# Two of eight context head groups are taken two heads-pairs one after the other, and the order of all work is merged anew

## What was changed

The first context group of batch 0 and the last of batch 1 are each split into two teams of one pair. The half maxima of such a group are reordered: the two for the last 65 keys of both pairs come first, then the 12 of pair 0, then the 12 of pair 1, so that team 0 has its shift after 14 and team 1 after 26. A unit of a team takes two key tiles of its two heads, again 128x1024 in one exponential; the last has one tile (65 x 512). A team has 7 units, so a split group has 14 in place of 13, two shifts and two copies of the sums in place of one. The two tiles of a unit gather in separate rows of the PSUM bank and are added when the output is turned back to tokens. The order string is a new merge of all streams; six of the fourteen `z`, which in part stood in the first 80 us, are now behind the sum of the last expert output.

```diff
+APART = (("c", 0, 0), ("c", B - 1, HG - 1))
+def teams(side, b):
+    out = []
+    for g in range(HG):
+        out += [(g, 0, 1), (g, 1, 1)] if (side, b, g) in APART else [(g, 0, HPG // 2)]
+    return out
-def units(side):
-    return HG * (QT if side == "s" else KT)
+def units(side, b):
+    out = []
+    for n, (_, _, pairs) in enumerate(TEAMS[side, b]):
+        tiles, step = (QT if side == "s" else KT), (2 if pairs == 1 else 1)
+        out += [(n, tuple(range(k, min(k + step, tiles)))) for k in range(0, tiles, step)]
+    return out
+def half_maxima_of(b, g, team):
+    return KT + 1 if ("c", b, g) in APART and team[1] == 0 else 2 * KT
...
+        def bank_of_maxima(b, g, k):
+            return (k - 1) % KT if ("c", b, g) in APART else k
...  half_scores
-                for j in range(2):
-                    last = mm(slot_banks(n)[0:r, hd, j * S:(j + 1) * S], kx[b][own, 2 * hg + j, kt * P:kt * P + r],
-                              qx[b][own, 2 * hg + j, :], start=True, stop=True)
+                for k, (pair, kt) in enumerate((2 * g + first + j, kt) for j in range(npair) for kt in tiles):
+                    r = keys_in("c", kt)
+                    last = mm(slot_banks(n)[0:r, hd, k * S:(k + 1) * S], kx[b][own, pair, kt * P:kt * P + r],
+                              qx[b][own, pair, :], start=True, stop=True)
...  sums
+                for k, (j, kt) in enumerate((first + j, kt) for j in range(npair) for kt in tiles):
+                    r = keys_in(side, kt)
                     for hd in range(2):
-                        h = 2 * j + hd
-                        last = mm(o_ps[32 * h:32 * h + VC, q0:S], v[0:r, kt, hg * HPG + h, :],
-                                  p[0:r, hd, j * nq:(j + 1) * nq], start=(kt == 0), stop=(kt == per - 1))
+                        at = 32 * (2 * k + hd)
+                        last = mm(o_ps[at:at + VC, q0:S], v[0:r, kt, g * HPG + 2 * j + hd, :],
+                                  p[0:r, hd, k * nq:(k + 1) * nq], start=(tiles[0] == 0),
+                                  stop=(kt >= (QT if side == "s" else KT) - 2 // npair))
...
+        def to_tokens(op):
+                    if npair == HPG // 2:
+                        last = tr(bank(op)[:, at:at + P], src, ident[:])
+                    else:
+                        for k in range(2):
+                            last = mm(bank(op)[:, at:at + HROW], src, ident[:, HROW * k:HROW * (k + 1)],
+                                      start=(k == 0), stop=(k == 1))
...  the end of the order string
-xsutxwwsxysusx2xsuussssussussu22ssu2s2xxxx22xxxsw2ussussxxxussussuyssussuuzzu233wwh333h33hhh33jh333chjjhh33h3h
-c3jh3hh333jhjhhj3hhjhhhhjjhhhjhjjhhhhjjhooojooooooo
+xxxmwssussmmussuysmmmmsssuussusus2suxx2xxsstussusswwcxxxussssyuxuss22uxssussc2222uuuxxx2y33h333h3hz3hhj33zz333hh
+h3jhjh333hh33jj3hh3hjhhhj3hhjhhhhjjhjhhhjhhjhjjhooojooozzzzzzoooo
```

More of the change, by code:

```diff
@@ L80, with last_unit, ends_team @@
 ROW = {name: n for n, name in enumerate(RNAMES)}
-def units(side):
-    return HG * (QT if side == "s" else KT)
+APART = (("c", 0, 0), ("c", B - 1, HG - 1))
[4 more added lines that the diff above has]
+    return out
+TEAMS = {(side, b): teams(side, b) for side in "sc" for b in range(B)}
+def units(side, b):
[4 more added lines that the diff above has]
+    return out
+UNITS = {key: units(*key) for key in TEAMS}
+def last_unit(side, b, n):
+    return max(u for u, (team, _) in enumerate(UNITS[side, b]) if team == n)
+def ends_team(op):
+    name, side, b, u = op
+    return last_unit(side, b, UNITS[side, b][u][0]) == u
+def half_maxima_of(b, g, team):
+    return KT + 1 if ("c", b, g) in APART and team[1] == 0 else 2 * KT
 def chain(side, b):
@@ L110, in maxima @@
 def maxima(groups):
-    for side, b, g in groups:
+    for side, b, i in groups:
+        g, first, _ = TEAMS[side, b][i]
         if side == "c":
-            yield from (("half_max", side, b, 2 * KT * g + n) for n in range(2 * KT))
+            begin = half_maxima_of(b, g, TEAMS[side, b][i - 1]) if first else 0
+            yield from (("half_max", side, b, 2 * KT * g + n)
+                        for n in range(begin, half_maxima_of(b, g, TEAMS[side, b][i])))
         else:
             yield from (("max", side, b, 3 * (g // 2) + k) for k in ((1 + g % 2,) if g % 2 else (0, 1)))
-        yield ("shift", side, b, g)
+        yield ("shift", side, b, i)
 def experts():
@@ L125, in rows_of_shift @@
 def rows_of_shift(side, b, g):
-    twice = side == "s" or (b, g) == (B - 1, HG - 1)
+    twice = side == "s" or (b, g) == (B - 1, len(TEAMS[side, b]) - 1)
     return ("shift_rows2" if twice else "shift_rows", side, b, g)
 def streams():
-    groups = [(side, b, g) for side in "sc" for b in range(B) for g in range(HG)]
-    tiles = [(side, b, u) for side in "sc" for b in range(B) for u in range(units(side))]
+    groups = [(side, b, g) for side in "sc" for b in range(B) for g in range(len(TEAMS[side, b]))]
+    tiles = [(side, b, u) for side in "sc" for b in range(B) for u in range(len(UNITS[side, b]))]
     return dict(
@@ L166 @@
 ORDER = """
[L167 to L173, removed]
-xsutxwwsxysusx2xsuussssussussu22ssu2s2xxxx22xxxsw2ussussxxxussussuyssussuuzzu233wwh333h33hhh33jh333chjjhh33h3h
-c3jh3hh333jhjhhj3hhjhhhhjjhhhjhjjhhhhjjhooojooooooo
+aaavmibikmmkrrmmrrmmmkktvdtmtssmmssuuxxxxtssmuuymxmymqxssmxxduumymuuyt000t00t00ssmxs00xvmks0yxuummmqvmmxmsxmmu
+duytxxmmummssmmmksmummmuyxtmmmsssmmxyumssxxsmzz0mssmmmmuumxmdu11dmtexxmssssmmumkssmmuummxkdumssssmmyzzmxxumsss
+smmummssxxmummx1mmssssm1xxummtummxxssmmussyxmmxxsxsuxmmssummussmssmummuup1mmssvssmssmme11uxuummxxssmmu1mssmmss
+xmxutmssmuxxmssmmuummssssdyx1vvxxmmsseummuvmsssmmsuxx1msuxxmssxsmmxumummssssmmum1xssmumssmtumsmsuummmsxxsxuuym
+sssexxxxxmmxsumssxmumsxmsumssmumssssmmdxuumxmssmussmmummssssxmmuutssmmuummwxxswsmuysxxsmmsxxsexuxmmssumssmmexe
+eusmssswwmmumssmuumssmmxxuuxmmssssmmummss22xtuwwwm2ssmssmmuumssmmsusmmssummumssxwwxssxmmuummssmssmyuxxuxxxxxxm
+ssmmuumxxmssssmmummmssu2twssm2uussxm2xmmwwsszummxssssuyuuss2mmmssxusxxxsmmxu2mmswssms2uumxxxss22tuussxxmssm2mu
+xxxmwssussmmussuysmmmmsssuussus2suxx2xxsstussusswwcxxxussssyuxuss22uxssussc2222uuuxxx2y33h333h3hz3hhj33zz333hh
+h3jhjh333hh33jj3hh3hjhhhj3hhjhhhhjjhjhhhjhhjhjjhooojooozzzzzzoooo
 """
@@ L274, in decoder_layer @@
         m_part = [sb(f"m_part{p}", [P, QT, HPG // 2, MCOLS], BF16) for p in range(2)]
-        osb = sb("osb", [P, HG, S])
+        osb = sb("osb", [P, max(len(team) for team in TEAMS.values()), S])
         rsum = {z: sb(f"rsum_{z}", [P, B, QT, H]) for z in "sc"}
@@ L434, in shift_of @@
         def shift_of(op, j, hd):
-            name, side, b, g = op
-            at, npair = slice(HROW * hd, HROW * hd + MROWS), HPG // 2
+            name, side, b, i = op
+            g, first, npair = TEAMS[side, b][i]
+            at, first = slice(HROW * hd, HROW * hd + MROWS), g * (HPG // 2) + first
             mb = bank(op, j).bitcast(BF16)[:, 0:npair * S].rearrange("p (pair q) -> p pair q", q=S)
-            return qx[b][at, g * npair:(g + 1) * npair, :], mb[at]
+            return qx[b][at, first:first + npair, :], mb[at]
         def slice_keys(n):
@@ L477, in summed_up @@
         def summed_up(op):
[L479 to L483, removed]
+            return sum(ends_team(o) for o in PLAN[:PLAN.index(op)] if o[0] == "sums")
         def sums_open(op):
             before = [o for o in PLAN[:PLAN.index(op)] if o[0] == "sums"]
-            return bool(before) and not ends_group(before[-1])
+            return bool(before) and not ends_team(before[-1])
         block = ctx.enter_context(nc.Block())
@@ L515, in spread_comb @@
                 if b == 0:
-                    sp.wait_ge(summed, SUMS["c", 0, units("c") - 1] + 1)
+                    sp.wait_ge(summed, SUMS["c", 0, len(UNITS["c", 0]) - 1] + 1)
                     sp.wait_ge(k_stored[B - 1], 16 * PARTS * NSL)
@@ L583, in half_scores @@
                 n = SLOT[op[1:]]
-                hg, kt = divmod(u, KT)
-                r = keys_in("c", kt)
+                team, tiles = UNITS["c", b][u]
+                g, first, npair = TEAMS["c", b][team]
                 if name == HALVES_IN_TURN[0]:
-                    if kt == 0:
-                        wait_shift(pe, "c", b, hg)
+                    if tiles[0] == 0:
+                        wait_shift(pe, "c", b, team)
                     at_least(pe, exped, n - 1)
                 own = half_rows(hd)
-                for j in range(2):
-                    last = mm(slot_banks(n)[0:r, hd, j * S:(j + 1) * S], kx[b][own, 2 * hg + j, kt * P:kt * P + r],
-                              qx[b][own, 2 * hg + j, :], start=True, stop=True)
+                for k, (pair, kt) in enumerate((2 * g + first + j, kt) for j in range(npair) for kt in tiles):
+                    r = keys_in("c", kt)
+                    last = mm(slot_banks(n)[0:r, hd, k * S:(k + 1) * S], kx[b][own, pair, kt * P:kt * P + r],
+                              qx[b][own, pair, :], start=True, stop=True)
```

(55 more changed lines are left out.)

## The program it belongs to

```python
def _attn(q_in, k_in, v_in, wq, bq, wk, bk, wv, bv, wo, bo, causal):
    Q = (q_in @ wq + bq).reshape(Bq, Sq, H, HD)
    Kp = (k_in @ wk + bk).reshape(Bq, Sk, H, HD)
    V = (v_in @ wv + bv).reshape(Bq, Sk, H, HD)
    scores = jnp.einsum('bqhd,bkhd->bhqk', Q, Kp) / jnp.sqrt(jnp.float32(HD))
    if causal:
        scores = jnp.where(mask, scores, -jnp.inf)
    a = jax.nn.softmax(scores, axis=-1)
    o = jnp.einsum('bhqk,bkhd->bqhd', a, V).reshape(Bq, Sq, Dm)
    return o @ wo + bo
def _moe(x, rw, rb, w1, b1, w2, b2):
    router_weights = jax.nn.softmax(xf @ rw + rb, axis=-1)
    topw, topi = jax.lax.top_k(router_weights, K)
    topw = jax.nn.softmax(topw, axis=-1)
    combine = jnp.zeros((T, E), xf.dtype).at[jnp.arange(T)[:, None], topi].add(topw)
    h = jax.nn.gelu(jnp.einsum('td,edf->etf', xf, w1) + b1[:, None, :], approximate=False)
    eo = jnp.einsum('etf,efd->etd', h, w2) + b2[:, None, :]
    return jnp.einsum('etd,te->td', eo, combine).reshape(x.shape)
x = _layernorm(x + _attn(x, x, x, sa_..., True), ln1_g, ln1_b)
x = _layernorm(x + _attn(x, encoder_output, encoder_output, ca_..., False), ln2_g, ln2_b)
x = _layernorm(x + _moe(x, router_w, ...), ln3_g, ln3_b)
```

## The kernel as it stood

| | |
|---|---|
| time, median of 3 (lowest to highest) | 286.72 us (286.61 to 286.98) |
| profiled execution, its own time | 287.31 us |
| its span, slowest core (core 6) | 285.7 us |
| PE, DVE, ACT, POOL busy | 261.4, 226.4, 200.8, 117.0 us |
| context exponentials and self exponentials, line 975 | 120, together 114.4 us |
| half maxima on VectorE, line 1139 | 192, together 121.2 us |
| last exponential starts at | 223.1 us |

### One profiled run, no edit

The page is one execution under the profiler, slowest core; times in us unless marked ns, Lnnn a source line. Parts: engine busy times, 40 slices in busy tenths (PEclk is TensorE's granted clock), DMA queues, the critical chain, the costliest instruction groups (busy, mean ns, idle before and its releaser), DMA issues.

```text
span 285.7 us, 8629 instructions; the slowest of 8 cores (283.3 to 285.7 us)
## 1 busy us (share of the span) xinstructions
PE 261.4 (91%) x2721; PEld 146.3 (51%) x2721; DVE 226.4 (79%) x464; ACT 200.8 (70%) x304; POOL 117.0 (41%) x189
## 2 busy tenths in 40 slices
PE   7699997888989899999999999999999979999992
PEld 3465454433233444355433444444332579999991
DVE  1798665488779989988899789998857478788995
ACT  2558655561368588877878777988999786996650
POOL 8026722570100744301001248668598546442342
PEclk9799999999579999999999999999999999999998
DMA  6922525048000002781000021802122140004001
GB/s 162 317 62 59 118 66 111 1 99 180 10 0 3 3 0 64 134 159 46 3 0 2 2 77 40 190 8 76 38 75 77 48 140 3 0 2 147 6 0 37
DMA packets 12778, 18.33 MB, mean 64 GB/s; under 512 B 2992, under 2 KB 6976, under 8 KB 12736
## 3 DMA queue, kind: packets, MB, share of 16 engines
q1 hardware_dynamic: 12592, 17.63, 24.2%
q10 hardware_dynamic: 144, 0.16, 0.3%
HBM read 15.05 MB, written 2.74 MB: 62 GB/s over the span
## 4 chain that ended last, share of the span: by engine, by line
PE 73%; DVE 10%; issue 9%; ACT 5%; POOL 1%; DVEq 1%; POOLq 0%; ACTq 0%
PE ps L651 19%; PE ps L690 12%; PE ps L592 9%; DVE m_raw_c L1139 4%; PE ps L774 3%; PE ps L706 2%; ACT pt L975 2%; PE ps L766 2%; PE ps L713 2%; PE ps L796 2%; PE ps L858 2%; PE ps L860 2%; PE ps L859 2%; PE ps L843 2%; PE ps L845 2%
## 5 line engine op out<-in xcount | busy, mean ns | idle before, releaser
L1139 DVE TENSOR_REDUCE m_raw_c<-ps 128x1 f32<-128x512 f32 x192 | 121.2, 685 | 15.3 <-PE ps L690 14.1
L975 ACT ACTIVATE pt<-ps 128x1024 f32<-128x1024 f32 (+1 forms) x120 | 114.4, 1000 | 23.4 <-PE ps L592 11.4
L690 PE MATMUL ps<-kx,qx 64*128 64x512 bf16 x192 | 59.2, 388 | 4.7 <-DVE m_raw_c L1139 2.3
L651 PE MATMUL ps<-pt,vc 128*9 128x256 f32 (+1 forms) x832 | 60.7, 381 | 1.3 <-ACT pt L975 0.8
L592 PE MATMUL ps<-qx,kx 64*128 64x256 bf16 (+1 forms) x416 | 46.8, 274 | 0.4 <-ACT pt L975 0.4
L1358 POOL TENSOR_TENSOR m_top<-mx,one 128x8 bf16<-128x8 f32 x16 | 3.2, 201 | 92.4 <-DVE mx L1158 45.4
L690 PEld LDWEIGHTS ps<-kx,qx 64*128 64x128 bf16 x192 | 16.6, 94 | 39.1 <-issue 36.1
L592 PEld LDWEIGHTS ps<-qx,kx 64*128 64x128 bf16 (+1 forms) x416 | 19.6, 95 | 18.7 <-issue 15.2
L904 ACT ACTIVATE ht<-ps,wc 128x256 f32<-128x256 f32 x64 | 25.7, 471 | 3.4 <-PE ps L845 2.6
L651 PEld LDWEIGHTS ps<-pt,vc 128*9 128x9 f32 (+1 forms) x832 | 15.0, 89 | 23.7 <-issue 19.3
L1305 POOL TENSOR_TENSOR w_hi<-stage,one 128x512 fp32r<-128x512 f32 x16 | 16.6, 1040 | 12.5 <-PE ps L651 9.7
(11 more groups left out here) (180 smaller groups left out, 442.6 us busy)
## 6 DMA issues: line engine op xcount, KB each, us to landing
stage<-in_w SPq DMA_DIRECT2D x16, 256.0 KB, 2.7
kx<-ck_scr SPq DMA_DIRECT2D x16, 150.1 KB
ck_scr<-k_part SPq DMA_DIRECT2D x18, 128.0 KB, 3.6
comb_rows<-comb_scr SPq DMA_DIRECT2D x8, 256.0 KB, 3.9
kx<-ck_scr SPq DMA_DIRECT2D x16, 100.1 KB
ctx_t<-in_ctx SPq DMA_DIRECT2D x6, 256.0 KB, 6.8
kx<-ck_scr SPq DMA_DIRECT2D x16, 50.0 KB
rows<-in_rows SPq DMA_DIRECT2D x1, 512.0 KB, 7.2
```

The costliest lines, as they stand in the source:

```text
L651: last = mm(o_ps[32 * h:32 * h + VC, q0:S], v[0:r, kt, hg * HPG + h, :], p[0:r, hd, j * nq:(j + 1) * nq], start=(kt == 0), stop=(kt == per ...
L690: last = mm(bank(op), qx[b][own, 2 * g + j, qt * P:(qt + 1) * P], kx[b][own, 2 * g + j, c * BANK:(c + 1) * BANK], start=True, stop=True)
L975: av(pt[k % PT][0:r, :, 0:w], slot_banks(n)[0:r, :, 0:w], ACT.Exp, scale=SCALE).then_inc(exped, 1)
L1139: rmax(raw[:, c:c + 1], bank(op), AX.X).then_inc(emptied(op), 1)
```

## Measured

Change in run time: -1.2%.

The changed kernel takes 283.81 us (283.22 to 285.37, 5 runs) against 286.96 us (286.61 to 287.02, 5 runs) before: a ratio of 0.9884 with a 95% interval of 0.9852 to 0.9915, so 3.15 us faster. The forecast was 283.7 us.

A forecast was written before the change was run, and what follows sets the result against it. ScalarE's exponentials behind the last maximum were taken to set the tail's pace, followed by the expert stage's 62 us; 5.0 us saved at best, about 40% lost, left 3 us: 283.7 us, range 281.2 to 286.8 us.

The forecast's parts named there:

- its sum: Tail: 5.5 us less, minus 0.37 us and about 0.1 us, gives 5.0 us; about 40% lost, 3 us gained.
- main step: Behind the last maximum: 7 units instead of 13, 6 x 0.92 = 5.5 us less, 5.0 us at best after added costs.
- crowding: Ahead of the last maximum: six moved units delay maxima on nearly full VectorE and TensorE; with a second shift, about 40% lost.
- best case: Behind the last maximum: 5.5 us less, minus 0.37 us output copy and about 0.1 us odd half unit: 5.0 us.
- the room: At the front, ScalarE nearly empty of exponentials from 65 to 80 us: six or seven can run some 8 us earlier.
- the stage behind the attention: Behind the last exponentials: the expert stage's 62 us, which the change was to leave as they are.
- The rival's clock: Half clock of 75 to 80 us lasts longer, costing the gain and 1.5 us: 288.2 us; slower by over 0.2%: 0.16.
- The reading of a full TensorE: TensorE recorded full also at 220 to 222 us, where ScalarE alone sets the pace: part of its fullness only modelled.

## Looking back

### Why the prediction was right, and where its sum was not

The forecast of 283.7 us met 283.81 us. Its main step was right, but that the number came so close is luck. The sum was 5.0 us saved behind the last maximum less 2.0 us of crowding ahead of it, 3.0 us in all. On core 1, whose clock hardly differs between the two profiles, 6.0 us were saved, 2.2 us lost to crowding, and 2.1 us lost behind the attention, for which the sum had nothing: 1.7 us in all. The rest of the measured 3.15 us came with a better clock on the slowest core, which the forecast had as a danger and not as a gain.

**The main cause held.** The forecast was that 7 units in place of 13 stand behind the last group's shift, whose maxima are gathered last, and that this saves 5.0 us at best. On core 1 the stretch from the last maximum to the last output copy fell from 17.0 to 11.0 us, 1.0 us more than this best case, and ScalarE's exponentials in it from 15.25 to 9.04 us. With the last group whole again in the new order the kernel took 291.29 us and 290.88 us in two placements, and the last copy stood 20.2 and, on a core little disturbed by the clock, 19.5 us behind the last maximum. That core took 285.4 us with a mean clock of 0.988, where the changed kernel's cores with the same mean clock took 281.6 and 281.2 us. So the shorter stretch, which the early shift of half of the last group makes possible, is the main cause of the 3.15 us.

**The crowding came out at its size, as a balance.** The forecast took 40% of the 5.0 us, 2.0 us, as lost to exponentials that move ahead of the last maximum; the 40% was a guess. The last maximum came 2.2 us later (205.7 to 207.9 us). The last group's maxima took 23.0 us in place of 18.9, with 20 exponentials in that stretch in place of 16, and began 2.0 us earlier.

**Where the room comes from was only half right.** The forecast saw it at the front, where six or seven exponentials could run some 8 us earlier. On core 1 the first context exponential did start 10 us earlier (68.0 in place of 78.2 us), but in the plan only three more stand ahead of the second group's shift, and still three ahead of the last shift of batch 0; seven stand ahead of the first shift of batch 1 and six ahead of the last. So half of the lead lies in the new order in the middle of the kernel. By the output copies, the lead grows from 2.6 us at the first group of batch 0 to 6.7 us at the first of batch 1. The lead looks needed: in the kernel before, ScalarE still had units of the group before to do behind the last maximum (until the output copy at 210.4 us, where the changed kernel has this copy at 205.7 us). With the last group alone split in the old order, the kernel took 293.57 us, and the stretch behind the last maximum kept its length (17.9 us). The new order also ends self-attention of batch 1 at 69.1 us in place of 80.0. What the front split is worth stays open: with the first group whole again the kernel took 303.13 and 299.2 us, but in orders moved by hand, and with both splits in the old order 315.77 us.

**That the stage behind the attention stays as it is was wrong.** The two key tiles of a unit are added when the output is turned to tokens, and the last turn grew from 1.06 to 2.53 us; the sum had no term for it. With plain transposes in its place, which leave out the addition, the kernel took 281.72 us, so that longer turn, with the one of batch 0, costs about 2.1 us. Four accumulated matmuls per token tile in place of one transpose stood in the diff and called for a term, with the recorded transposes as the nearest bound. Another 0.6 us was lost between the turn and the end. The six matmuls on zeros that moved to the end are not it: from the end of the last matmul ahead of them to the end of the span it is 5.3 us before and after. What it is was not traced.

**The rival's clock went the other way.** The strongest danger named was a half clock at 75 to 80 us that lasts longer. Before, core 6 had the 1.2 GHz level from 72 to 82 us and a mean clock of 0.973, and took 285.7 us where core 1 took 283.3; in the profile after, core 1 had it from 74 to about 77 us, and no core had a mean under 0.988. As the time is that of the slowest core, this gave back part of what the turn cost: 4.1 us from slowest to slowest core in the two profiles, against 1.7 us on core 1, and 3.1 against 1.9 us over more executions. Why the half clock is shorter after was not tested. The danger itself was real: with the first group whole, the clock was at 0.50 from 75 to 85 us. The Trainium skill, "TensorE: Matmul & The Clock Gate", Part 1, has the clock follow how busy TensorE has been, between 1.2 and 2.4 GHz; with the last group whole the trace agrees: TensorE was 0.71 us busy of 3, and then had a granted clock of 0.50. Core 6 before is no such case: from 72 to 82 us TensorE is recorded as busy for 9.90 us of 10, and the granted clock stayed at about 0.50; but the recorded busy time is modelled.

**The reading of a full TensorE stays open.** The forecast took part of its 2.00 us busy of 2 as modelled only. It is recorded full near the last maximum both before and after. The four more exponentials in the stretch of the last group's maxima made it 4.1 us longer, 1.0 us each, and a unit's scores and sums are recorded with 0.40 and 0.62 us of TensorE and its exponential with about 0.92 us of ScalarE, which had 21.70 us busy of 23.02 there. So this stretch doesn't show that TensorE had room; either engine can have set the pace. The Trainium skill, "Perfetto Trace Analysis", section "Identifying the Most-Contended Engine", says of matmul busy time that it is not a good measure of how near the peak TensorE is; these rows neither confirm nor refute it. The forecast also read 7 exponentials in 5 us: this count includes those cut by the ends of the stretch, and its sum rightly used 0.92 us each.

### What to carry to other kernels

Splitting the last group of a pipeline shortened its tail here only where the consumer had caught up by then; look at what the consumer does in the last microseconds before the last producer result, here ScalarE, still busy with the group before. Split and order belong together: on this kernel, whose engines walk one fixed order, undoing or adding a split by moving a few letters cost 4 to 29 us against the kernel before. Price the way back too: a layout that needs an addition later paid for it here behind the last copy, where nothing hid it. And where the time is that of the slowest core, compare cores with the same granted clock first: here they gained 1.7 to 1.9 us, the kernel 3.15 us.

### What the runs showed of the hardware

A float32 matmul of 64 columns was dearer than a transpose of 128. Adding the two key tiles takes four such matmuls per token tile, and they stand in the trace as eight records of 0.12 us, 1.00 us together; a transpose stands as one record, and eight of them took 1.06 us. So a matmul cost 0.25 us, a transpose 0.13 us. Each of the eight records has its own weight load of 128x128, 192 ns by the median against 141 ns for those of the transposes, and these loads had 0.97 us of the 1.00 us. So the loads, not the columns, probably set the pace; no run here separates the two.

Idle time of TensorE cost twice. With the last group whole and nothing to cover its shift, TensorE waited 2.87 and then 0.78 us; the clock fell to the 1.2 GHz level in the first wait and stayed there until about 217 us, in which the units came every 1.52 us in place of 0.92.
